# Running a graph layer's feature pass inside the last steps of its edge pass

## The chip, the cores and the metric

One core of a Trainium2 chip. The metric is the device time of one execution in microseconds (us), the median over repeated runs; a profile of one execution gives the rows. The engines are TensorE (PE; its weight loads are PEld), VectorE (DVE), ScalarE (ACT), GpSimd (POOL) and SyncE (SP), which here only issues transfers. Each has its own instruction stream, and they meet through semaphores.

## The reference, cut to what matters

A graph of 3125 nodes with 128 features and 100000 edges, sorted by their destination, runs through four blocks: mean aggregation (2 layers), a gated recurrent update, this one, and attention (3 layers). Each block adds its result to its input and normalizes. The change is in the third block:

```python
vn = broadcast(vn_emb)                          # one virtual node
h = x
for l in range(3):
    h_in = h + vn
    edge_emb = edge_attr @ conv_edge_w[l] + conv_edge_b[l]
    msg = relu(h_in[src] + edge_emb)
    agg = segment_sum(msg, dst)
    z = h_in + agg
    z = relu(z @ conv_w1[l] + conv_b1[l]) @ conv_w2[l] + conv_b2[l]   # 128 -> 256 -> 128
    z = z * (bn_gamma[l] * inv) + bn_beta[l]
    if l < 2:
        z = relu(z)
    z = z + h_in
    if l < 2:                                   # the virtual node's own two layers
        vt = sum(h_in) + vn
        m = relu((vt @ vn_w1[l] + vn_b1[l]) * (vn_g1[l] * inv) + vn_be1[l])
        m = relu((m @ vn_w2[l] + vn_b2[l]) * (vn_g2[l] * inv) + vn_be2[l])
        vn = vn + m
    h = z
```

All arithmetic is in float32.

## The kernel before

The nodes are padded to 3200, 25 tiles of 128. The edges are cut into 196 groups of 512. A **step** pairs one group with one tile; a group whose edges reach over a tile's end is taken once for each tile, so there are 196 + 25 - 1 = 220 steps (0 to 219), and step s belongs to group g and tile t with s = g + t. Tile t is therefore complete for certain once step 195 + t is done, whatever the data are. About four groups belong to each of the last tiles, and some forty to the first.

The third block is called gin in the code. It has three **passes** (l = 0, 1, 2), each an edge pass and a feature pass behind it.

In the edge pass of layer l:

- GpSimd gathers the source rows of each group out of a table in DRAM, four indirect transfers of 128 rows a group (L543), into a ring of eight buffers. It takes the groups in pairs. It waits until TensorE has used up the group that was in the buffer eight groups before (semaphore "projected"), and tells the others with "landed" once a group is there.
- SP loads the edge data of a step (L451), four steps ahead.
- TensorE multiplies the edge data by the edge weights (`project`, L910), adds the gathered rows by a product with the identity (`add_rows`, L918), and, after ScalarE's ReLU, sums the messages by destination with a product by a one-hot matrix (`scatter`, L806). In the first pass alone it also turns the one-hot matrix (L935), which ScalarE copies (L683) and SP stores for a later block.
- ScalarE applies the ReLU (`rectify`, L678), VectorE makes the one-hot matrix of the next step (L1076) and adds the sums of the step to `agg` (L1290).

In TensorE's stream the order of a step s is: projection of s+1, scatter of s, added rows of s+1. `walk` writes out the first 12 steps and runs the others in a loop of two turns of 104 steps (`rounds=13` times 8).

The feature pass follows when all 220 steps are done, over seven pieces of columns (six of 512 nodes and one of 128): VectorE adds `agg` and the features `ht` (L1319), TensorE makes the two halves of the first layer and then the second layer (all in the helper's line L798), ScalarE empties each (L616), VectorE adds the residual and the virtual node (L1322, or L1325 in the last layer). For the next pass TensorE transposes the 25 tiles (L784), ScalarE copies them (L614), and SP stores seven pieces into the one table `node_table` (L385). GpSimd begins the next pass when all seven have landed. Ahead of the feature pass of l < 2 the virtual node goes through its two layers, four products with one column and their evictions (L942, L699, L947, L703, L1317). After the third pass the result is transposed and normalized (VectorE L1327 and on), and the attention block begins with a table of its own.

The order across engines is set by two kinds of semaphore: `turn`, which counts whole stages in the order that `stages()` lists, and `piece[p]`, which counts stages of one piece of columns. Stages of the feature pass wait by piece.

## Time and profile before

| | |
|---|---|
| median of 3 runs | 11209.69 us |
| lowest and highest run | 11181.58 and 11210.72 us |
| the profiled execution's own time | 11203.72 us |
| its span, first to last instruction | 11201.9 us |
| mean granted TensorE clock | 0.796 |
| the three edge passes with their feature passes | about 2000 to 5894 us of the span |

The profiled execution is one run; sums made from its rows stand against its own time. The page gives the busy time of each engine over the span; the table by stretch does the same for parts of it; the order of time lists instructions with start, duration, engine, line, operation, how many were merged, and in square brackets how long the engine stood idle before and what ended that. An entry SPq is the issue of a transfer, and "issue" is time in which the profile shows nothing that the engine waited for.

### The profile page before, as it was taken

Reading aid. Unit: us, or ns where it says so; the run is one execution under the profiler, and the core shown is the slowest. Engines: PE = TensorE matmul, PEld = TensorE weight load, DVE = VectorE, ACT = ScalarE, POOL = GpSimd, SP = SyncE. Lnnn points to the kernel's source line nnn. Section 1 sums busy time; section 2 is a strip of 40 time slices with the busy share of each in tenths; the row PEclk is TensorE's granted clock in tenths of the full one; section 3 lists DMA queues with packets and bytes.
Section 4 is the critical chain, followed back from the end, with each engine's and each line's share of the span. In section 5 each row is a group of like instructions: output and inputs, shape, how many; then the busy total and the mean of one; then the engine's idle time right before and its main releaser. Section 6 shows DMA issues by size and latency. Waiting matters only on the chain.

```text
span 11201.9 us, 174392 instructions
## 1 busy us (share of the span) xinstructions
PE 7487.5 (67%) x43333; PEld 4918.1 (44%) x43334; DVE 5111.4 (46%) x14634; ACT 3374.1 (30%) x10389; POOL 4643.1 (41%) x5386
## 2 busy tenths in 40 slices
PE   5999999567765666556665566665656665666665
PEld 2444598344443333333333444444444443444443
DVE  5888731211111111111115556666555666555667
ACT  1001220111120111111114445555444555444444
POOL 0000000566546666466554444443444443444442
PEclk9999999778877778777787777777777777777777
DMA  1001285222221111111112222221222221222221
GB/s 36 18 35 47 118 333 183 63 69 72 69 65 48 49 47 48 44 49 47 46 42 55 58 58 58 58 57 52 59 57 57 58 58 53 59 58 60 58 59 49
DMA packets 501741, 731.50 MB, mean 65 GB/s; under 512 B 128746, under 2 KB 406593, under 8 KB 485012
## 3 DMA queue, kind: packets, MB, share of 16 engines
q1 hardware_dynamic: 350484, 414.14, 11.2%
q0 software_dynamic: 150528, 308.58, 10.5%
q8 instruction: 343, 5.62, 0.2%
q14 instruction: 386, 3.16, 0.1%
HBM read 597.78 MB, written 124.32 MB: 64 GB/s over the span
## 4 chain that ended last, share of the span: by engine, by line
PE 24%; issue 18%; another core or an unknown queue 14%; DVE 13%; DVEq 2%; ACT 0%; DMA 0%; SPq 0%; POOL 0%; ACTq 0%; POOLq 0%
PE ps L806 5%; PE ps L982 4%; PE ps L918 4%; PE ps L910 4%; PE ps L985 3%; DVE ps L1428 2%; PE ps L993 2%; PE ps L1019 1%; DVE hr L1465 1%; DVE w L1417 1%; DVE w L1433 1%; DVE scanned L1423 1%; DVE sval L1410 1%; DVE mdif L1404 1%
## 5 line engine op out<-in xcount | busy, mean ns | idle before, releaser
L543 POOL DMA_INDIRECT rows_and_onehots<-node_table,idx x4704 | 4511.3, 959 | 2494.0 <-issue 1368.2
L806 PE MATMUL ps<-rows_and_onehots,w 128*128 128x128 f32 x5280 | 921.6, 330 | 1374.6 <-issue 1318.5
L538 POOL COPY idx<-src_g 128x8 int32 (+1 forms) x594 | 114.0, 192 | 3902.4 <-DMA node_table<-hr 2327.6
L806 PEld LDWEIGHTS ps<-rows_and_onehots,w 128*128 128x128 f32 x5280 | 830.1, 235 | 1880.7 <-issue 1768.6
L1290 DVE TENSOR_TENSOR agg<-agg,ps 128x128 f32 x660 | 189.5, 287 | 3027.3 <-remote 2036.4
L678 ACT ACTIVATE w<-ps 128x512 f32<-128x512 f32 x663 | 395.8, 597 | 3308.1 <-remote 1983.2
L1019 PE MATMUL ps<-ident,scanned 20*128 20x20 f32 (+1 forms) x1332 | 328.9, 322 | 1352.5 <-DVE scanned L1423 982.2
L1417 DVE TENSOR_TENSOR w<-rows_and_onehots,ps 128x512 f32<-128x512 f32 x669 | 458.7, 686 | 1644.9 <-remote 1451.2
L982 PE MATMUL ps<-w_L_gnn_We,hr 128*128 128x512 f32 x1344 | 1078.6, 896 | 97.8 <-issue 45.1
L985 PEld LDWEIGHTS ps<-xrb,w 128*128 128x128 bf16 x8064 | 704.2, 123 | 606.0 <-issue 606.0
L993 PE MATMUL ps<-hr,rows_and_onehots 128*128 128x132 f32 (+1 forms) x5280 | 920.7, 327 | 2.2 <-DVE hr L1465 2.2
L1019 PEld LDWEIGHTS ps<-ident,scanned 20*128 20x128 f32 (+1 forms) x1332 | 260.6, 243 | 1470.2 <-DVE scanned L1423 1025.4
L918 PE MATMUL ps<-rows_and_onehots,ident 128*128 x1326 | 868.8, 744 | 7.3 <-issue 5.0
L755 ACT ACTIVATE hr<-iota_d,dloc 128x128 f32<-128x128 f32 x2724 | 860.0, 386 | 13.0 <-remote 6.6
L993 PEld LDWEIGHTS ps<-hr,rows_and_onehots 128*128 128x128 f32 x5280 | 793.9, 228 | 2.7 <-DVE hr L1465 2.7
L910 PE MATMUL ps<-w_L_conv_edge,ea 65*128 65x512 f32 x1326 | 770.8, 666 | 29.0 <-DMA ea<-in_ea 24.8
L985 PE MATMUL ps<-xrb,w 128*128 x8064 | 764.9, 263 | 0.0
L824 PE MATMUL ps<-w,xrb 128*128 128x512 bf16 x3080 | 614.9, 357 | 104.5 <-DVE w L1183 104.5
L745 ACT ACTIVATE scl<-mdif 128x4 f32<-128x4 f32 (+1 forms) x660 | 133.2, 202 | 1555.3 <-DVE mdif L1404 1187.2
L1076 DVE TENSOR_TENSOR rows_and_onehots<-dloc,ps 128x512 f32<-128x512 f32 x663 | 451.7, 682 | 156.9 <-issue 155.9
L737 ACT ACTIVATE agg<-agg,scl x1980 | 501.9, 317 | 16.3 <-DVE agg L1459 13.4
L824 PEld LDWEIGHTS ps<-w,xrb 128*128 128x128 bf16 x3080 | 284.0, 98 | 419.3 <-issue 109.0
(227 smaller groups left out, 11269.6 us busy)
## 6 DMA issues: line engine op xcount, KB each, us to landing
w<-turned_onehots_bf SPq DMA_DIRECT2D x672, 128.0 KB
rows_and_onehots<-node_table,idx POOLq DMA_INDIRECT x4704
hr<-in_ea SPq DMA_DIRECT2D x672, 64.0 KB
w<-adjacency_turned SPq DMA_DIRECT2D x26, 1600.0 KB, 7.1
adjacency<-rows_and_onehots SPq DMA_DIRECT2D x25, 1600.0 KB, 5.2
adjacency_turned<-rows_and_onehots SPq DMA_DIRECT2D x25, 1600.0 KB, 13.0
rows_and_onehots<-adjacency_turned SPq DMA_DIRECT2D x24, 1600.0 KB, 7.6
turned_onehots_bf<-w SPq DMA_DIRECT2D x224, 128.0 KB
```

The lines of the kernel that those rows point to most:

```text
L543: pool.indirect_dma_start(out=G[q][:, (i % CH) * D:(i % CH + 1) * D], out_offset=None, in_=table[:, :], in_offset=bass.IndirectOffsetOnAxi ...
L737: m = act.activation(w, w, ACT.Identity, scale=scl[u % 2][:, h:h + 1])
L755: act.activation(far[:, c * P:(c + 1) * P], iota_d[:, :], ACT.Abs, scale=-1.0, bias=dloc[:, bass.ds((s + AHEAD) * CH + c, 1)]).then_inc(S[ ...
L806: m = pe.matmul(bank(u % 2, P), rows[u][:, c * D:(c + 1) * D], OH[u][:, c * P:(c + 1) * P], start=(c == 0), stop=(c == CH - 1))
L824: m = pe.matmul(to, TARGETS[u % 2][:, c * P:(c + 1) * P], of, start=(isinstance(s, int) and s == 0 and c == 0), stop=(c == CH - 1), skip_g ...
L910: pe.matmul(bank(2 + u % 2), ea1[u % 4][:, :], W["L2_conv_edge"][:, l * CH * D:(l + 1) * CH * D], start=True, stop=False)
L918: pe.matmul(bank(2 + u % 2), ident[:, :], Gall[:, bass.ds(at, CH * D)], start=False, stop=True).then_inc(S["projected"], 1)
L982: pe.matmul(term[u % 2], ea4[u], W[f"L3_gnn_We{l}"][:, :], start=True, stop=False)
L985: m = pe.matmul(term[u % 2][:, c * D:(c + 1) * D], OHTB[u][:, c * P:(c + 1) * P], right[k], start=False, stop=(c == CH - 1 and k == 2))
L993: m = pe.matmul(sums, OH[u][:, c * P:(c + 1) * P], WT[u % 2][:, c * H * (C + 1):(c + 1) * H * (C + 1)], start=(c == 0), stop=(c == CH - 1))
L1019: pe.matmul(scan_back, scanned[0:KH + CH, :], ident[0:KH + CH, 0:KH + CH], start=True, stop=True).then_inc(S["scan_back"], 1)
L1417: dve.tensor_tensor(msg[u % 2], rows_of_step(u), term[u % 2], ALU.add).then_inc(S["summed"], 1)
```

## The change

The feature pass is taken out of the place behind the edge pass and done piece by piece in its last steps.

- `walk` gets a parameter `tail`: the last 32 steps are written out one by one behind the loop, which now has two turns of 88 steps (`rounds=11`).
- Piece p is finished at step `DONE[p]`: 198, 202, 206, 210, 214, 218, and 219 for the piece of 128. `finished_tiles(s)` gives, for a step, the pieces and how many steps ago each was finished (`at`). At 0 VectorE adds `agg` and `ht`; at 1, 2, 3 TensorE and ScalarE make the first half, the other half and the second layer; at 3 VectorE adds the residual; at 4 TensorE transposes and ScalarE copies. Each engine does its part at the end of its step's body. What is left after step 219 runs on for up to five more rounds of `finish_tiles`.
- The virtual node goes into steps 190 to 194.
- The features of a piece go through one PSUM bank (bank 6; the piece of 128 uses bank 4), and the intermediate results lie in `xr` and `hr` in place of `w1`, `w2` and `hr`.
- SP stores the first four pieces after its loads of steps 207, 211, 215 and 219, and the other three behind the last load. There are two tables in DRAM, used in turn by the passes.
- New semaphores (`END`) take the place of `turn` and `piece` for these stages.

The diff, cut:

```diff
+TAIL = 32
+DONE = [GROUPS - 1 + (c + w) // P - 1 for c, w in COLS]
+VIRTUAL = STEPS - TAIL + 2
-        table = nc.dram_tensor("node_table", (NP, D), F32, kind="Internal").ap()
+        tables = [nc.dram_tensor(f"node_table{i}", (NP, D), F32, kind="Internal").ap() for i in range(2)]
+        TABLE_OF = {name: tables[k % 2] for k, name in enumerate(PASS_TABLES)}
-        def walk(eng, body, ahead=0, rounds=1, each_turn=None):
+        def walk(eng, body, ahead=0, rounds=1, each_turn=None, tail=0):
...
-            with eng.Fori(0, (STEPS - PEEL) // span) as j:
+            with eng.Fori(0, (STEPS - PEEL - tail) // span) as j:
...
+            for s in range(STEPS - tail, STEPS):
+                body(s, s % RING)
+        def finished_tiles(s):
+            for p, (c, w) in enumerate(COLS):
+                yield p, s - DONE[p], slice(c, c + w), bank(6 if w == 512 else 4, w)
+        def first_half(p, w):
+            return xr[:, NP + p % 3 * 512:NP + p % 3 * 512 + w]
... SP
-                with sp.Fori(1, NSG // RING) as j:
+                last = NSG - 3 * RING if stores else NSG
+                with sp.Fori(1, last // RING) as j:
                     for u in range(RING):
                         load(j * RING + u, u)
+                for s in range(last, NSG):
+                    load(s, s % RING)
+                    stores(s)
...
+                def early_rows(s, l=l, store_rows=store_rows):
+                    for p, done in enumerate(DONE[:4]):
+                        if l < 2 and s == done + 9:
+                            store_rows(p)
... behind the pass's last loads (and, in the first pass, the last stores of turned one-hots)
+                if l < 2:
+                    for p in range(4, len(COLS)):
+                        store_rows(p)
... ScalarE
+                def finish_tiles(s, S=S, l=l):
+                    for p, at, cs, made in finished_tiles(s):
+                        for k in range(2):
+                            if at == 1 + k:
+                                act.wait_ge(END[f"up_{k}"], l * len(COLS) + p + 1)
+                                act.activation(first_half(p, cs.stop - cs.start) if k == 0 else hr[:, cs], made, ACT.Relu,
+                                               bias=W["col_L2_gnn_conv_b1"][:, 2 * l + k:2 * l + k + 1]
+                                               ).then_inc(END[f"up_{k}_out"], 1)
+                        if at == 3:
+                            act.wait_ge(END["down"], l * len(COLS) + p + 1)
+                            act.activation(xr[:, cs], made, ACT.Relu if l < 2 else ACT.Identity, scale=bnv[:, 2 * l:2 * l + 1],
+                                           bias=bnv[:, 2 * l + 1:2 * l + 2]).then_inc(END["down_out"], 1)
+                        if at == 4 and l < 2:
+                            act.wait_ge(END["turned"], l * len(COLS) + p + 1)
+                            act.copy(hr[:, cs], made).then_inc(END["rows_out"], 1)
...
                     rectify(s + 1, (u + 1) % RING)
                     if copies and on(s - 1):
                         copy_turned(s - 1, u - 1)
+                    if isinstance(s, int):
+                        virtual_node(s)
+                        finish_tiles(s)
...
-                walk(act, body, rounds=13)
+                walk(act, body, rounds=11, tail=TAIL)
                 if l == 0:
                     copy_turned(STEPS - 1, STEPS - 1)
                     for i in range(2):
                         act.wait_ge(onehots_stored[i], ALL_STORED[i])
+                for s in range(STEPS, STEPS + 4):
+                    finish_tiles(s)
... TensorE
+                def finish_tiles(s, S=S, l=l, up=up, down=down):
+                    for p, at, cs, made in finished_tiles(s):
+                        if at == 1:
+                            pe.wait_ge(END["finished"], l * len(COLS) + p + 1)
+                            if cs.stop == NP:
+                                if l == 0:
+                                    pe.wait_ge(onehots_copied, STEPS)
+                            elif p > 0:
+                                pe.wait_ge(END["rows_out" if l < 2 else "down_out"], l * len(COLS) + p)
+                            elif l < 2:
+                                pe.wait_ge(END["virtual_down_out"], l + 1)
+                            pe.matmul(made, up[0], xr[:, cs], start=True, stop=True).then_inc(END["up_0"], 1)
+                        if at == 2:
+                            pe.wait_ge(END["up_0_out"], l * len(COLS) + p + 1)
+                            pe.matmul(made, up[1], xr[:, cs], start=True, stop=True).then_inc(END["up_1"], 1)
+                        if at == 3:
+                            pe.wait_ge(END["up_1_out"], l * len(COLS) + p + 1)
+                            pe.matmul(made, down[0], first_half(p, cs.stop - cs.start), start=True, stop=False)
+                            pe.matmul(made, down[1], hr[:, cs], start=False, stop=True).then_inc(END["down"], 1)
+                        if at == 4 and l < 2:
+                            pe.wait_ge(END["residual"], l * len(COLS) + p + 1)
+                            for i, t in enumerate(range(cs.start // P, cs.stop // P)):
+                                m = pe.transpose(made[:, i * P:(i + 1) * P], ht[:, t * P:(t + 1) * P], ident[:, :])
+                            m.then_inc(END["turned"], 1)
...
-                walk(pe, body, rounds=13)
+                walk(pe, body, rounds=11, tail=TAIL)
+                for s in range(STEPS, STEPS + 5):
+                    finish_tiles(s)
-            transpose_all("gin transpose", w1)
+            transpose_all("gin transpose", xr)
... VectorE
+                def finish_tiles(s, S=S, l=l):
+                    if l < 2 and s == VIRTUAL + 4:
+                        dve.wait_ge(END["virtual_down_out"], l + 1)
+                        dve.tensor_tensor(vn[:, :], vn[:, :], vt[:, :], ALU.add).then_inc(END["virtual_node"], 1)
+                    for p, at, cs, _ in finished_tiles(s):
+                        if at == 0:
+                            dve.wait_ge(S["added"], s + 1)
+                            dve.tensor_tensor(xr[:, cs], agg[:, cs], ht[:, cs], ALU.add).then_inc(END["finished"], 1)
+                        if at == 3:
+                            dve.wait_ge(END["down_out"], l * len(COLS) + p + 1)
+                            if l < 2:
+                                dve.wait_ge(END["virtual_node"], l + 1)
+                                dve.scalar_tensor_tensor(out=ht[:, cs], in0=xr[:, cs], scalar=vn[:, 0:1], in1=ht[:, cs],
+                                                         op0=ALU.add, op1=ALU.add).then_inc(END["residual"], 1)
+                            else:
+                                dve.tensor_tensor(xr[:, cs], xr[:, cs], ht[:, cs], ALU.add).then_inc(END["residual"], 1)
...
                     load_steps(s + 1, (u + 1) % RING)
                     one_hot(s + 1, (u + 1) % RING, S)
                     add_sums(s, u, S)
-                walk(dve, body, rounds=13)
+                    if isinstance(s, int):
+                        finish_tiles(s)
+                walk(dve, body, rounds=11, tail=TAIL)
+                for s in range(STEPS, STEPS + 4):
+                    finish_tiles(s)
+                dve.wait_ge(END["residual"], (l + 1) * len(COLS))
```

The stages of the feature pass and of the virtual node that stood behind `walk` on each engine are removed with it.

## Rows read from the trace of the kernel before

**Rows 1.** The page, busy time of each engine over the span.

```profile
PE 7487.5 (67%) x43333; PEld 4918.1 (44%) x43334; DVE 5111.4 (46%) x14634; ACT 3374.1 (30%) x10389; POOL 4643.1 (41%) x5386
```

**Rows 2.** Busy times by stretch: length, engines with instructions, granted clock, DMA share, GB/s.

```profile
1999.50:3246.30 1246.80, 854.42 (x3366) 541.87 (x3366) 194.09 (x422) 224.46 (x419) 760.46 (x881) 0.79 0.25 69
3246.30:3278.50 32.20, 31.50 (x154) 21.39 (x155) 9.40 (x21) 10.73 (x20) 0.00 (x0) 0.91 0.16 52
...
4538.30:4567.10 28.80, 28.02 (x118) 16.51 (x118) 9.40 (x21) 6.01 (x11) 0.00 (x0) 0.93 0.04 12
...
5840.00:5869.80 29.80, 28.98 (x118) 16.87 (x118) 9.40 (x21) 6.01 (x11) 0.00 (x0) 0.90 0.04 12
```

**Rows 3.** Order of time, last steps of the second pass: start, duration, engine, line.

```profile
4562.31 1.13 PE L806 MATMUL ps<-rows_and_onehots,w 128*128 128x128 f32 x8
4563.27 1.02 PE L918 MATMUL ps<-rows_and_onehots,ident 128*128 x2
...
4564.13 1.02 PE L910 MATMUL ps<-w_L_conv_edge,ea 65*128 65x512 f32 x2
4564.33 0.60 ACT L678 ACTIVATE w<-ps 128x512 f32<-128x512 f32 x1 [2.13 <-PE ps L918]
...
4565.03 1.13 PE L806 MATMUL ps<-rows_and_onehots,w 128*128 128x128 f32 x8
```

**Rows 4.** Order of time, behind the second pass's last step.

```profile
4570.41 3.90 DVE L1319 TENSOR_TENSOR w<-agg,ht 128x512 f32<-128x512 f32 x7
...
4577.45 0.69 ACT L616 ACTIVATE w<-ps,w_col_L_gnn_conv_b 128x512 f32<-128x512 f32 x1 [0.17 <-PE ps L798]
...
4586.54 0.78 ACT L616 ACTIVATE w<-ps,bnv 128x512 f32<-128x512 f32 x1 [1.06 <-PE ps L798]
...
4587.43 0.75 DVE L1322 SCALAR_TENSOR_TENSOR ht<-w,vn,ht 128x512 f32<-128x512 f32 x1 [13.12 <-ACT w L616]
...
4595.31 2.89 PE L784 MATMUL ps<-ident,ht 128*128 128x128 f32 x25
...
4596.09 3.18 ACT L614 COPY hr<-ps 128x512 f32<-128x512 f32 x7
...
4603.89 0.44 POOL L538 COPY idx<-src_g 128x8 int32<-128x8 int32 x2 [68.19 <-DMA node_table<-hr]
```

**Rows 5.** Chain of waits between second and third pass: start, length, what.

```profile
4571.25 23.80 PE ps L798 x52
...
4597.67 0.55 SPq L385
...
4600.86 2.98 DMA node_table<-hr
```

**Rows 6.** Order of time around the end of the first pass.

```profile
3276.92 1.05 PE L806 MATMUL ps<-rows_and_onehots,w 128*128 128x128 f32 x8
...
3284.18 0.59 ACT L699 ACTIVATE vm<-ps,vb,vs 128x1 f32<-128x1 f32 x2 [3.74 <-DMA turned_onehots_bf<-w]
...
3320.19 0.44 POOL L538 COPY idx<-src_g 128x8 int32<-128x8 int32 x2 [76.17 <-DMA node_table<-hr]
```

**Rows 7.** Order of time around the end of the third pass.

```profile
5840.74 2.05 PE L806 MATMUL ps<-rows_and_onehots,w 128*128 128x128 f32 x8 [7.26 <-issue]
...
5846.00 1.08 PE L806 MATMUL ps<-rows_and_onehots,w 128*128 128x128 f32 x8
...
5867.73 1.13 PE L806 MATMUL ps<-rows_and_onehots,w 128*128 128x128 f32 x8
...
5894.39 0.68 DVE L1327 TENSOR_TENSOR w<-ps,res 128x512 f32<-128x512 f32 x1
```

**Rows 8.** Order of time, a burst among the second pass's last gathers.

```profile
4512.27 0.60 ACT L678 ACTIVATE w<-ps 128x512 f32<-128x512 f32 x1 [9.53 <-remote]
...
4520.94 0.94 POOL L543 DMA_INDIRECT rows_and_onehots<-node_table,idx  x1 [2.99 <-PE ps L918]
```

**Rows 9.** The gathers' line: duration min/median/max in ns, first and last start.

```profile
L543 POOL DMA_INDIRECT rows_and_onehots<-node_table,idx x4704: 938/944/1574, 1999.5 to 11097.3; - x196
```

More of the change, by code:

```diff
@@ L88, in stages @@
     yield from pieces(("pe", "gru transpose"), ("act", "gru transposed"))
+    yield from pieces(("pe", "gin 0 rows"), ("act", "gin 0 rows out"))
     for l in range(3):
-        yield from pieces(("pe", f"gin {l} rows"), ("act", f"gin {l} rows out"))
         yield from whole(("dve", f"gin {l} edges"))
-        if l < 2:
-            yield from whole(("pe", f"gin {l} virtual up"), ("act", f"gin {l} virtual up out"),
-                             ("pe", f"gin {l} virtual down"), ("act", f"gin {l} virtual down out"),
-                             ("dve", f"gin {l} virtual node"))
-        yield from pieces(("dve", f"gin {l} add"), ("pe", f"gin {l} up 0"), ("act", f"gin {l} up 0 out"),
-                          ("pe", f"gin {l} up 1"), ("act", f"gin {l} up 1 out"), ("pe", f"gin {l} down"),
-                          ("act", f"gin {l} down out"), ("dve", f"gin {l} residual"))
     yield from pieces(("pe", "gin transpose"))
@@ L303, in build @@
         SUMS = ("sage 2 edges", "gru edges")
+        END = {k: sem(f"gin_{k}") for k in ("graph_sum", "virtual_up", "virtual_up_out", "virtual_down", "virtual_down_out",
+                                            "virtual_node", "finished", "up_0", "up_0_out", "up_1", "up_1_out", "down",
+                                            "down_out", "residual", "turned", "rows_out")}
         GIN = [sems(f"gin {l} edges", "projected", "rectified", rows=1) for l in range(3)]
@@ L683, in copy_turned, with virtual_node, body @@
                     act.copy(turned16[u % 2], bank(4 + u % 2)).then_inc(onehots_copied, 1)
-                def body(s, u, rectify=rectify, copies=l == 0):
+                def virtual_node(s, S=S, l=l):
+                    if l < 2 and s == VIRTUAL + 1:
+                        act.wait_ge(END["virtual_up"], l + 1)
+                        for k in range(2):
+                            v = act.activation(vm[:, k:k + 1], bank(6)[:, k:k + 1], ACT.Relu,
+                                               scale=vs1[:, 2 * l + k:2 * l + k + 1], bias=vb1[:, 2 * l + k:2 * l + k + 1])
+                        v.then_inc(END["virtual_up_out"], 1)
+                    if l < 2 and s == VIRTUAL + 3:
+                        act.wait_ge(END["virtual_down"], l + 1)
+                        act.activation(vt[:, :], bank(6)[:, 2:3], ACT.Relu, scale=vs2[:, l:l + 1],
+                                       bias=vb2[:, l:l + 1]).then_inc(END["virtual_down_out"], 1)
+                def finish_tiles(s, S=S, l=l):
+                    for p, at, cs, made in finished_tiles(s):
+                        for k in range(2):
+                            if at == 1 + k:
[10 more added lines that the diff above has]
+                            act.copy(hr[:, cs], made).then_inc(END["rows_out"], 1)
+                def body(s, u, rectify=rectify, copies=l == 0, virtual_node=virtual_node, finish_tiles=finish_tiles):
                     rectify(s + 1, (u + 1) % RING)
@@ L1314, in _ @@
                 finish(S)
-                if l < 2:
-                    stage(f"gin {l} virtual node")
-                    dve.tensor_tensor(vn[:, :], vn[:, :], vt[:, :], ALU.add).then_inc(turn, 1)
-                for p, cs, _ in pieces(f"gin {l} add"):
-                    dve.tensor_tensor(w1[:, cs], agg[:, cs], ht[:, cs], ALU.add).then_inc(piece[p], 1)
-                for p, cs, _ in pieces(f"gin {l} residual"):
-                    if l < 2:
-                        dve.scalar_tensor_tensor(out=ht[:, cs], in0=w1[:, cs], scalar=vn[:, 0:1], in1=ht[:, cs],
-                                                 op0=ALU.add, op1=ALU.add).then_inc(piece[p], 1)
-                    else:
-                        dve.tensor_tensor(w1[:, cs], w1[:, cs], ht[:, cs], ALU.add).then_inc(piece[p], 1)
             for p, cs, ts in pieces("gin norm stats"):
```

75 lines of the change are left out of this document (35 added, 40 removed).

## The prediction, made before the changed kernel ran

> **What bounds the kernel now.** I read the page first: over the whole span no engine is busy for more than 67% [rows 1], so the average names no bound and the change has to be priced in its own stages. The second view is the table of busy times by stretch [rows 2]. The reader is to see two kinds of stretch in it. In the body of a feature pass (first row) GpSimd is busy for 760 of 1247 us, in 784 gathers of 128 rows that each take 0.94 us and come at best 1.25 us apart, and TensorE has slack. From the last gathered rows to the last step (second to fourth row) GpSimd does nothing and TensorE is busy for 31.50 of 32.20, 28.02 of 28.80 and 28.98 of 29.80 us, at a granted clock of 0.90 to 0.93, that is nearly always at its upper level of 2.4 GHz: there TensorE is the bound, and each column added to it is paid.
>
> The third view is the order of time around the end of the second pass. One step goes from scatter to scatter in 2.72 us [rows 3]: scatter 0.96, rows added 0.86, projection 0.90, with no hole. After the last step the two layers run over all 25 tiles with nothing beside them, then the residual, the transposes, the copies and seven stores; only then does GpSimd begin the next pass, after 68.19 us of standing [rows 4]. The chain of waits agrees: 23.80 us of that gap are L798, the two layers [rows 5]. The next pass needs every row of the table (sources are random), so this gap is serial, and what shortens it shortens the kernel.
>
> **The gap that is removed.** I measure from the start of the last step's scatter to what must begin next. First pass: 3276.92 to GpSimd's list at 3320.19, 43.27 us [rows 6]. Second: 4565.03 to 4603.89, 38.86 us [rows 3, 4]. Third: 5867.73 to the first addition of the closing norm at 5894.39, 26.66 us [rows 7]. Together 108.79 us in the 3 passes.
>
> **What stays of it.** Six pieces of 512 nodes and one of 128 are finished at steps 198, 202, 206, 210, 214, 218 and 219 of 0 to 219. So the sixth (step 218) and seventh still run behind the last scatter. For the second pass, from that scatter: scatter and added rows 0.96 + 0.86 = 1.82; first layer half, 1.06 until ScalarE may read it (the time from L918 at 4563.27 to ScalarE at 4564.33), its ReLU 0.69; the other half 1.1 and 0.69; second layer, two products, 0.86 + 1.06, and 0.78 for its scale [rows 3, 4]. That is 8.1. Residual 0.75, four transposes 4/25 of 2.89 = 0.46 plus 0.2 to be seen, copy 4/25 of 3.18 = 0.51 [rows 4]: 10.1 with the hand-overs. The seventh piece, a quarter as wide, is interleaved one step later and ends about 1.5 behind: 11.7. Then one store, 0.55 to issue and 2.98 to land [rows 5]: 15.3 us until GpSimd starts. The stores of the fifth and sixth are issued earlier and hide under this. In the first pass ScalarE meets its wait for the turned one-hots' stores, 3.74 us [rows 6], between the piece's two halves instead of under the virtual node: +3.5, 18.8 us. In the third there are no transposes and no store, and the closing transposes start when VectorE has the last residual: 11.0 us. Sum 45.1. These products stand apart, so some will run at the lower level, 1.2 GHz, where L806 takes 2.05 instead of 1.08 [rows 7]; with all of them there the sum grows by 3.9 a pass. I take 1.5 a pass: 49.6. The gap term is 108.8 - 49.6 = 59.2 us, between 52 and 63.7.
>
> **What is put into the steps.** A product of 512 columns takes the 0.86 from L918 to L910 [rows 3]. A piece of 512 costs TensorE two for the first layer, two for the second and four transposes, 0.86 + 0.86 + 1.72 + 0.46 = 3.9 us at the upper level. The pieces meet two regimes.
> The last gathered rows let step 210 go. The fourth and fifth pieces lie wholly behind that, as do the third's transposes and perhaps its second layer: 7.8 + 0.5 to 2.2 us where TensorE has no hole [rows 2, 3]. I take 9.0 in the first two passes and 7.4 in the third, which has no transposes: 25.4 us, between 22 and 32 (its first steps are at the lower level).
> The first and second pieces run in gather steps. There TensorE works in bursts between waits (in one ScalarE waited 9.53 us until step 205's rows). But GpSimd's next four gathers wait for projection 207, two steps on, and it stood 2.99 us for that at 4520.94 [rows 8]. So what lies in that burst ahead of that projection, one half or one second layer (0.86 to 1.7 in the earlier burst, 1.72 to 3.4 in this one), delays the gathers; the rest has the waits as cover. I take 3.5 a pass, 10.5, between 0 (if it too is done while TensorE stands) and 15.3.
>
> **What I cost at nothing.** ScalarE's evictions follow step s's rectify and have 2.7 us until the next one, of which they need 0.69 to 0.78. VectorE's residual waits for the scaled second layer and holds up the one-hot queued behind it: about 5.3 us after the step's scatter, one-hot at 6.0, needed at 7.6 when the step is stretched by the product. Without that stretch, in two steps of 2.72, it would be 0.6 us late. The virtual node (7 tiny products' worth of hand-overs) goes to steps 190 to 194, under the gathers. SP's first four stores stand after its loads 207, 211, 215 and 219, nine steps behind the piece, when the rows are long there; queued behind them are loads of edge data four steps ahead. Were they late, one store's issue, 0.55, would be seen. The second table lets these stores run while the first is still being read; there is no extra traffic. GpSimd itself gains no instruction. For the early store beside the last gathers I keep 0 to 2 us a pass in the bounds.
>
> **Sum.** 59.2 - 25.4 - 10.5 = 23.3 us less. The profiled execution took 11203.72 us (span 11201.9, 1.8 around it): 11180.4, say **11180 us**, 0.21% below. That execution lies 6 us under the median shown, 11209.69, and inside the runs, 11181.58 to 11210.72. With every term at its good end: 63.7 - 22 = 41.7, 11162; at its bad end: 52 - 32 - 15.3 - 6 = -1, 11205.
>
> **Rivals.**
> *More cover.* The halves in the gather bursts are done while TensorE stands anyway, and the closing products stay at the upper level: 34 to 42 us, about 11166, faster. For it: TensorE waited over 9 us ahead of a burst [rows 8]. Against it: GpSimd's 2.99 us for a projection inside the burst.
> *VectorE holds up the gathers.* Per pass three additions (0.69) and two residuals (0.75) fall beside gathers, 3.6 us; if each stopped GpSimd for its whole length, 10.7 us in all would be lost: 11191. Against it: of 4704 gathers the longest took 1574 ns, the median 944 [rows 9], so no gather was ever lengthened by a whole 0.69 us. The rule behind this is in the Trainium skill, page "SBUF — State Buffer", section "SBUF: two separate sides": VectorE with two SBUF inputs and a GpSimd operation that reads SBUF exclude each other for a whole instruction. Both operands of these additions are in SBUF; by that rule the 11191 holds, by the row less than that.
> *Hand-overs show.* TensorE waits four times for each piece (sum, two evictions, residual); if each stopped it for 1 us in the tail (pieces four and five, 3 passes, 24 us), nothing would be gained: 11200 to 11205. For it: the one-hot margin above is 1.6 us. Against it: all other hand-overs are a whole step apart.
> *The tail loses its clock.* Stops between the inserted products let the clock fall in the last ten steps. A step at the lower level took 5.26 us (5840.74 to 5846.00, [rows 7]) against 2.72: 25 us in ten steps, 8 more for the pieces, 100 in three passes: 11280, slower. It turns slower by more than the bound below once some six of the ten steps run low. Against it: the inserts make TensorE busier, and the granted clock there is 0.90 to 0.93 now. The Trainium skill, page "TensorE: Matmul & The Clock Gate", Part 1, says that the throttled state is the default and activity releases it, which speaks for the forecast here.
>
> **How the numbers follow.** Forecast 0.50, more cover 0.29, VectorE 0.07, hand-overs 0.08, clock 0.06. A difference of under 0.3%, 34 us, is about what a measurement of this kernel cannot tell from no change. Faster by more: the cover case and the upper edge of the forecast, 0.31. Slower by more: the clock case and a little of the hand-overs, 0.07. Within: 0.62. The likeliest case alone spans 11168 to 11193; the range takes in the bounds of the terms and the spread of the runs shown: 11152 to 11208.
>
> **What would show it.** GpSimd's standing ahead of the second and third pass falls from 76.17 and 68.19 us to about 61 and 54 [rows 6, 4]; from last scatter to its list about 20 and 17 us; to the closing norm 12.5. Steps 211 to 218 take 3.5 to 4.5 us in three of four, not 2.72. GpSimd's wait in the burst at projection 207 grows from 2.99 to 4 to 6 us. L806 stays near 1.1 us in the tail. The prediction is wrong if the tail's steps grow by more than the products put into them, if the gather part of a pass (1247 us) changes by over 5 us, or if the closing pieces take over 20 us behind the last scatter in the second pass.

## The result, and the profile after

The kernel after took 11157.42 us (median of 6 runs, 11153.01 to 11170.81) against 11210.01 for the kernel before beside it (6 runs): a ratio of 0.9958, 95% interval [0.9945, 0.9970], 47 us by the ratio (34 to 62 by its interval). The same pair gave 0.9973 [0.9959, 0.9988] in a second group of runs and 0.9955 [0.9943, 0.9968] on another chip. So it is faster by 0.27 to 0.45%, where 0.21% was forecast; 11157 lies inside the range that was given and below the 11168 to 11193 of the likeliest case alone, and the first and third ratio fall into the case "faster by more" than 0.3%, which was given a chance of 0.31.

The profiled execution of the kernel after spans 11153.2 us at a mean granted clock of 0.796. `scatter` is now L857, `add_rows` L969, `project` L961, the gathers L573 and the lists L568; the first layer is L1002 and L1005, the second L1008 and L1009, their evictions L734 and L739, the residual L1402, the transposes L1013, their copy L743 and the stores L469.

First the end of the second pass in order of time, to be held against [rows 3, 4] (start, duration, engine, line):

```profile
4569.98 1.05 PE L857 MATMUL ps<-rows_and_onehots,w 128*128 128x128 f32 x8
...
4573.54 1.13 PE L1005 MATMUL ps<-xrb,w_L_gnn_conv_w 128*128 128x512 f32 x2 [0.78 <-ACT xrb L734]
...
4575.44 1.12 PE L1008 MATMUL ps<-xrb,w_L_gnn_conv_w 128*128 128x512 f32 x2 [0.56 <-ACT hr L734]
...
4578.28 0.75 DVE L1402 SCALAR_TENSOR_TENSOR ht<-xrb,vn,ht 128x512 f32<-128x512 f32 x1 [6.40 <-ACT xrb L739]
...
4581.53 0.27 ACT L743 COPY hr<-ps 128x128 f32<-128x128 f32 x1 [0.81 <-PE ps L1013]
...
4583.41 0.44 POOL L568 COPY idx<-src_g 128x8 int32<-128x8 int32 x2 [50.77 <-DMA node_table<-hr]
```

From the last scatter to GpSimd's list it is 13.43 us, where it was 38.86. The products stand apart (0.56 to 0.78 us of waiting before them) and still take 1.12 and 1.13, near the upper clock level (the granted clock of this close is 0.95). From the end of the last copy to the list it is 1.6 us; the chain of waits has 1.53 of that as the store:

```profile
4581.53 0.28 ACT hr L743
4581.81 0.02 issue
4581.82 1.53 DMA node_table<-hr
```

The end of the first pass, against [rows 6]:

```profile
3285.50 1.05 PE L857 MATMUL ps<-rows_and_onehots,w 128*128 128x128 f32 x8
...
3293.70 0.69 ACT L734 ACTIVATE hr<-ps,w_col_L_gnn_conv_b 128x512 f32<-128x512 f32 x1 [3.79 <-DMA turned_onehots_bf<-w]
...
3294.44 1.44 PE L1008 MATMUL ps<-xrb,w_L_gnn_conv_w 128*128 128x512 f32 x2 [3.60 <-ACT hr L734]
...
3295.67 1.91 PE L1009 MATMUL ps<-hr,w_L_gnn_conv_w 128*128 128x512 f32 x2
...
3303.57 0.44 POOL L568 COPY idx<-src_g 128x8 int32<-128x8 int32 x2 [55.50 <-DMA node_table<-hr]
```

Here it is 18.07 us: ScalarE meets its wait for the turned one-hots, 3.79 us, between the two halves, TensorE stands 3.60 for it, and L1009 then takes 1.91, the lower level (the granted clock of this close is 0.86). The third pass, against [rows 7], is 11.33:

```profile
5866.32 1.13 PE L857 MATMUL ps<-rows_and_onehots,w 128*128 128x128 f32 x8
...
5877.65 0.69 DVE L1424 TENSOR_TENSOR w<-ps,res 128x512 f32<-128x512 f32 x1 [1.15 <-PE ps L835]
```

Next the last steps of the second pass:

```profile
4544.81 1.05 PE L857 MATMUL ps<-rows_and_onehots,w 128*128 128x128 f32 x8
4548.28 1.05 PE L857 MATMUL ps<-rows_and_onehots,w 128*128 128x128 f32 x8
4552.61 1.05 PE L857 MATMUL ps<-rows_and_onehots,w 128*128 128x128 f32 x8
4555.66 1.05 PE L857 MATMUL ps<-rows_and_onehots,w 128*128 128x128 f32 x8
```

A step with one half in it takes 3.47, with the second layer 4.33, with the transposes 3.05; before it was 2.72. The first pass is otherwise, as its steps also turn the one-hot matrix: there a step took 3.05 before (from 3273.87 to the 3276.92 of [rows 6]), and now takes 3.91 with a half, 4.77 with the second layer and 3.49 with the transposes:

```profile
3273.87 1.06 PE L806 MATMUL ps<-rows_and_onehots,w 128*128 128x128 f32 x8
```

```profile
3253.34 1.05 PE L857 MATMUL ps<-rows_and_onehots,w 128*128 128x128 f32 x8
...
3257.25 1.05 PE L857 MATMUL ps<-rows_and_onehots,w 128*128 128x128 f32 x8
...
3261.16 1.05 PE L857 MATMUL ps<-rows_and_onehots,w 128*128 128x128 f32 x8
...
3265.93 1.05 PE L857 MATMUL ps<-rows_and_onehots,w 128*128 128x128 f32 x8
...
3269.42 1.05 PE L857 MATMUL ps<-rows_and_onehots,w 128*128 128x128 f32 x8
```

And the table of busy times by stretch, from the ReLU of step 210 to the last scatter of each pass (columns as in [rows 2]):

```profile
3248.61:3285.50 36.89, 36.89 (x177) 23.27 (x176) 12.80 (x25) 17.20 (x30) 0.00 (x0) 1.00 0.20 58
...
4534.86:4569.98 35.12, 34.42 (x136) 20.95 (x137) 13.18 (x26) 12.51 (x20) 0.00 (x0) 0.91 0.09 24
...
5832.78:5866.32 33.54, 32.84 (x125) 19.15 (x125) 12.70 (x26) 10.97 (x17) 0.00 (x0) 0.92 0.03 10
```

TensorE is idle for 0 to 0.7 us there, and the granted clock is 0.91 to 1.00, where it was 0.90 to 0.93. Cut in this way, every pass falls into a **gather part** (first list to the ReLU of step 210), a **tail** (to the last scatter) and a **close** (to the next list or norm). Two pairs of profiles, each before to after, summed over three passes:

| us | first pair | second pair | predicted |
|---|---|---|---|
| close | 108.79 to 42.83: -65.96 | 108.54 to 42.84: -65.70 | -59.2 |
| tail | 85.03 to 105.55: +20.52 | 84.40 to 106.10: +21.70 | +25.4 |
| gather part | 3701.67 to 3723.82: +22.15 | 3705.94 to 3727.42: +21.48 | +10.5 |
| the three passes | -23.29 | -22.52 | -23.3 |
| the rest of the span | -25.4 | +5.6 | 0 |

In these two pairs the close and the tail repeat within 1.2 us. The rest of the span runs the same instructions in both kernels, save that attention takes two tables in turn.

### The profile page after: what moved, and what is told of

It is laid out like the page before. It is cut to its first block, busy times and chain, and to the rows that moved or that the text cites. A ratio compares the mean times of both kernels' runs of the same rounds, so it can differ in the third digit from the quotient of the medians.

```text
span 11153.2 us, 173848 instructions
## 1 busy us (share of the span) xinstructions
PE 7475.7 (67%) x43333; PEld 4912.2 (44%) x43334; DVE 5112.9 (46%) x14634; ACT 3387.6 (30%) x10389; POOL 4662.4 (42%) x5386
## 4 chain that ended last, share of the span: by engine, by line
PE 47%; issue 22%; another core or an unknown queue 14%; DVE 14%; DVEq 2%; ACTq 0%; DMA 0%; ACT 0%; POOL 0%; SPq 0%; POOLq 0%
PE ps L875 11%; PE ps L857 7%; PE ps L969 6%; PE ps L961 5%; PE ps L1067 4%; PE ps L906 4%; PE ps L1070 3%; DVE ps L1525 2%; PE ps L1078 2%; PE ps L1104 1%; DVE hr L1562 1%; DVE w L1514 1%; PE ps L1031 1%; DVE w L1530 1%
## 5 line engine op out<-in xcount | busy, mean ns | idle before, releaser
L573 POOL DMA_INDIRECT rows_and_onehots<-node_table,idx x4704 | 4530.3, 963 | 2520.3 <-issue 1367.6
L857 PE MATMUL ps<-rows_and_onehots,w 128*128 128x128 f32 x5280 | 915.6, 328 | 1368.8 <-issue 1267.0
L568 POOL COPY idx<-src_g 128x8 int32 (+1 forms) x594 | 114.3, 192 | 3806.2 <-DMA node_table<-hr 2286.4
L857 PEld LDWEIGHTS ps<-rows_and_onehots,w 128*128 128x128 f32 x5280 | 830.6, 235 | 1865.7 <-issue 1699.4
L1067 PE MATMUL ps<-w_L_gnn_We,hr 128*128 128x512 f32 x1344 | 1078.5, 896 | 92.3 <-issue 49.6
L969 PE MATMUL ps<-rows_and_onehots,ident 128*128 x1326 | 860.3, 738 | 8.6 <-POOLq L583 4.9
L961 PE MATMUL ps<-w_L_conv_edge,ea 65*128 65x512 f32 x1326 | 768.1, 663 | 23.4 <-DMA ea<-in_ea 17.7
```

The source lines that it names most:

```text
L573: pool.indirect_dma_start(out=G[q][:, (i % CH) * D:(i % CH + 1) * D], out_offset=None, in_=table[:, :], in_offset=bass.IndirectOffsetOnAxi ...
L857: m = pe.matmul(bank(u % 2, P), rows[u][:, c * D:(c + 1) * D], OH[u][:, c * P:(c + 1) * P], start=(c == 0), stop=(c == CH - 1))
L961: pe.matmul(bank(2 + u % 2), ea1[u % 4][:, :], W["L2_conv_edge"][:, l * CH * D:(l + 1) * CH * D], start=True, stop=False)
L969: pe.matmul(bank(2 + u % 2), ident[:, :], Gall[:, bass.ds(at, CH * D)], start=False, stop=True).then_inc(S["projected"], 1)
L1067: pe.matmul(term[u % 2], ea4[u], W[f"L3_gnn_We{l}"][:, :], start=True, stop=False)
```

## The experiments

All are compared with the kernel before on the same chip. The first four ran together (before: 11220.96 us, 35 runs).

**Both kernels again.** No edit.

> The kernel before, unchanged, profiled a second time. It tells how far a stage's length varies between two executions of one program. Variation theory (the 32 us that the attention block is shorter in the changed kernel's profile are chance): the three attention passes, 1772, 1765 and 1739 us from list to list and end, come out otherwise by 10 to 20 us each, and the gather parts of the three feature passes (1247, 1218, 1236 us) by as much. Rival, code or tables: each repeats within 5 us, and the ratio is 1.000.

> The changed kernel, unchanged, profiled a second time and timed again. Variation theory: the attention passes (1750, 1754, 1739 us) move by 10 to 20 us, and the ratio to before comes out nearer to the 0.998 of my sum. Rival, code or tables: they repeat within 5 us, and the ratio is again about 0.9955. Either way the parts that the change touches repeat: 18, 13.4 and 11.3 us from the last scatter to the next list or norm.

Before: 1.0009 [0.9996, 1.0023]. After: 11178.82 us, 0.9973 [0.9959, 0.9988], the second pair of the table. The attention block, from its first list to the end, took 5276.6 us in the first profile of before and 5243.5 in that of after; in this pair 5265.2 and 5268.3. The same program of after thus moves by 25 us there, and the 33 us by which the first profiles differ are not shown to be of the change.

**Two tables alone.** The kernel before with

```diff
-        table = nc.dram_tensor("node_table", (NP, D), F32, kind="Internal").ap()
+        tables = [nc.dram_tensor(f"node_table{i}", (NP, D), F32, kind="Internal").ap() for i in range(2)]
```

and the passes taking them in turn.

> The kernel before with the two tables in DRAM alone, used in turn by all six gathering passes; the feature pass stays behind the edge pass. Table theory (a table that is not rewritten while it was just read makes the attention passes shorter): 20 to 32 us less, ratio 0.997 to 0.998, all of it in the attention block. Rivals (code position, variation, my sum): no change, ratio 1.000.

1.0006 [0.9992, 1.0020], closes of 43.57, 38.85 and 26.66 us, and 5265.8 for the attention block: nothing.

**The last 32 steps written out, nothing moved.**

```diff
-                walk(pe, body, rounds=13)
+                walk(pe, body, rounds=11, tail=32)
```

on TensorE, ScalarE and VectorE, and SP's last 24 loads.

> The kernel before with the last 32 steps of the feature passes written out on ScalarE, TensorE and VectorE, and the last 24 loads on SP, nothing moved: only the length of the loops and the place of all later instructions change. Code theory: the attention block is 20 to 32 us shorter, ratio 0.997 to 0.998. Rivals (tables, variation): within 5 us, ratio 1.000.

0.9992 [0.9979, 1.0005]: nothing in the time. Its profiled execution was a long one (11230.86 us, its median 11202.01). One row of it matters below:

```profile
4535.15 0.94 POOL L548 DMA_INDIRECT rows_and_onehots<-node_table,idx  x1 [8.33 <-PE ps L923]
```

The next four ran on another chip (before: 11333.87 us, 15 runs).

**The tail's products twice.**

```diff
+                            if p in (3, 4):
+                                pe.matmul(made, up[0], xr[:, cs], start=True, stop=True)
                             pe.matmul(made, up[0], xr[:, cs], start=True, stop=True).then_inc(END["up_0"], 1)
...
```

and likewise the other three products.

> The kernel after the change, but TensorE makes each of the four products of the fourth and fifth pieces (the two halves and the two products of the second layer) twice, the second time over the first in the same bank, so that the result is the same. My theory is that the last steps are bound by TensorE and that the stretch of a step is the product put into it: two pieces of four products of 0.86 us more, +6.9 us a pass from the ReLU of step 210 to the last scatter (35.1 to about 42 us in the second pass), +20.6 us in all, against the kernel after the change near 11180 to 11200. The rival that the hand-overs (waits of TensorE for ScalarE's evictions and VectorE's sums) stretch the steps leaves room in them: under +3 us a pass, under 9 in all.

0.9970 [0.9956, 0.9984] against 0.9951 [0.9935, 0.9968] for the kernel at the end of this group: about 21 us more, with intervals that overlap; the profiles settle it. The table by stretch, here and in that kernel, second pass:

```profile
4545.70:4586.70 41.00, 40.31 (x153) 23.29 (x153) 13.18 (x26) 12.37 (x20) 0.00 (x0) 0.96 0.08 21
```

```profile
4543.32:4578.18 34.86, 34.16 (x137) 20.88 (x138) 13.18 (x26) 12.48 (x20) 0.00 (x0) 0.92 0.09 24
```

The three tails are 45.33, 41.00 and 39.99, together 126.32 against 104.20: 22.1 us for 20.6 put in. TensorE binds the tail; waiting for hand-overs leaves no room in it.

**The bursts' products twice.** The same edit for pieces 0 and 1.

> The kernel after the change, but TensorE makes each of the four products of the first and second pieces twice, in the steps that run beside the gathers. My theory of the gather bursts: what lies ahead of projections 202 and 207, one half of the first piece and one second layer of the second, delays the next gathers, the rest is covered by TensorE's waits: GpSimd's wait at projection 207 grows by 1.7 to 3.4 us and that at 202 by 0 to 1.7, about +3.5 us a pass and +10 in all. The rival of more cover: both waits stay as they are, 0 in all. The rival that there is no cover at all: +6.9 us a pass, +20.6 in all. The stretch from the ReLU of step 210 to the last scatter stays at 34 to 38 us in every case.

0.9953 [0.9935, 0.9971]: no difference from 0.9951, but intervals of this width hold 0 and 10 us and nearly 20. The waits did not settle it either: at projection 207 they were 4.28, 6.03 and 7.76 us, in the kernel without the edit 4.26, 7.88 and 8.12. Nor did the gather parts: 3755.07 together, against 3748.37 in that kernel and 3731.41 in the one with the tail's products twice. These two run the same instructions there and lie 17 us apart, so a single profile of a gather part is uncertain by that much.

**Every piece four steps later.**

```diff
-DONE = [GROUPS - 1 + (c + w) // P - 1 for c, w in COLS]
+LATER = 4
+DONE = [GROUPS - 1 + (c + w) // P - 1 + LATER for c, w in COLS]
```

with four more rounds behind the last step, and the fourth piece's store there too.

> The kernel after the change, with every piece taken up four steps later, so that one piece of 512 nodes more falls behind the last step (the first three pieces' rows are stored beside the loads, the other four behind the last). TensorE's work in the last ten steps and in the bursts stays the same in size. My theory is that a piece in the steps costs its products alone (3.4 to 3.9 us) or less, and one behind them a whole chain of product, eviction, product, eviction, product, eviction, residual, transposes, copy, 8 to 10 us: from last scatter to the next pass's list 18.1 and 13.4 become 27 and 22 us, the closing norm's 11.3 becomes 18 to 19, and the time is 24 to 28 us over that of the kernel after the change, close to that of the kernel before. The rival that only TensorE's work counts, wherever it stands: +3.9 us a pass, some 11 in all.

0.9993 [0.9982, 1.0003]: the gain is gone. The closes are 31.17, 22.26 and 19.31, 29.9 us over those of the kernel after in its first profile. In order of time in the second pass, the additional piece begins when the piece ahead of it has been copied, and each of its steps waits for the one before:

```profile
4601.07 0.58 ACT L744 COPY hr<-ps 128x512 f32<-128x512 f32 x1 [1.53 <-PE ps L1014]
4601.80 1.10 PE L1003 MATMUL ps<-xrb,w_L_gnn_conv_w 128*128 128x512 f32 x2 [0.77 <-ACT hr L744]
4602.93 0.69 ACT L735 ACTIVATE xrb<-ps,w_col_L_gnn_conv_b 128x512 f32<-128x512 f32 x1 [1.28 <-PE ps L1003]
...
4609.22 0.66 PE L1014 MATMUL ps<-ident,ht 128*128 128x128 f32 x4 [1.44 <-DVE ht L1403]
```

Behind the steps a piece of 512 nodes costs 8.0 to 13.1 us (the most in the first pass, with its wait for the turned one-hots), in the tail 3.4 to 3.9 for its products and transposes: it is the chain, not TensorE's work, that makes the place dear.

**The wait for the turned one-hots behind the last pieces.**

```diff
                 if l == 0:
                     copy_turned(STEPS - 1, STEPS - 1)
-                    for i in range(2):
-                        act.wait_ge(onehots_stored[i], ALL_STORED[i])
                 for s in range(STEPS, STEPS + 4):
                     finish_tiles(s)
+                if l == 0:
+                    for i in range(2):
+                        act.wait_ge(onehots_stored[i], ALL_STORED[i])
```

> The kernel after the change, with ScalarE's wait for the stored turned one-hots of the first pass put behind the last pieces in place of ahead of them (the buffers it guards are not written by these). My theory, by which this wait stands in the chain at the end of the first pass, expects 18.1 us from last scatter to the next list to become 14 to 15, as in the second pass, and the time 3.5 us less, below what the runs can tell. The rival that the chain waits there for the sixth and seventh pieces anyway leaves 18 us as it is.

0.9951 [0.9935, 0.9968]. The close of the first pass is 13.85 us, 4.2 less than in the kernel after and 4.6 and 4.9 less than in the two kernels of this group with the products doubled (18.45 and 18.77), which have the wait in its old place; ScalarE now has no wait between the halves:

```profile
3293.25 1.05 PE L858 MATMUL ps<-rows_and_onehots,w 128*128 128x128 f32 x8
```

```profile
3298.40 0.69 ACT L734 ACTIVATE hr<-ps,w_col_L_gnn_conv_b 128x512 f32<-128x512 f32 x1 [0.74 <-PE ps L1006]
```

```profile
3307.10 0.44 POOL L568 COPY idx<-src_g 128x8 int32<-128x8 int32 x2 [51.64 <-DMA node_table<-hr]
```

This is the version to keep. That it beats the kernel after rests on this stretch alone; the two were not timed on one chip, and the runs could not tell 4 us.

The last four ran on a third chip (before: 11356.49 us, 17 runs).

**The kernel after a third time.**

> The kernel after the change once more, on the chip of the next three kernels, as what they are compared with. Its terms were so far: last scatter to what begins next 18.1, 13.4 and 11.3 us in the three passes; from the ReLU of step 210 to the last scatter 37, 35 and 34 us; both theories of the gather bursts expect these again, and a time 0.2 to 0.5% under the kernel before.

0.9955 [0.9943, 0.9968]; closes 19.69, 13.56 and 11.32, tails 40.41, 34.12 and 33.20, gather parts together 3747.15. In the first pass the third piece's second layer stood behind the ReLU of step 210 here and ran at the lower level (2.08 and 1.92 us), ahead of it in the first profile: that tail is longer by 3.5 us for it. Its wait at projection 207 in the second pass was 2.73 us.

**The bursts' products left out.**

```diff
-                            pe.matmul(made, up[0], xr[:, cs], start=True, stop=True).then_inc(END["up_0"], 1)
+                            n = cs.stop - cs.start if p > 1 or p == l == 0 else 1
+                            pe.matmul(made[:, 0:n], up[0], xr[:, cs.start:cs.start + n], start=True, stop=True).then_inc(END["up_0"], 1)
...
```

and likewise the other products. This leaves out 511 of 512 columns in 23 of the 24 products, so the features of these two pieces are not computed.

> The kernel after the change with TensorE's layer products of the first and second pieces cut to one column (all but one of 24, which is left whole); so these pieces are not computed, while their sums, evictions, transposes and stores remain. It asks what the products beside the gathers cost. My term for them, 3.5 us a pass, expects the time 10 us under the run of the kernel after the change beside it, and the three stretches from a pass's first list to the ReLU of step 210 10 us shorter together. The rival of more cover expects no difference. The rival that the products are paid whole expects 20 us.

0.9946 [0.9932, 0.9959], 10 us under the run before it, which is the control of this group; gather parts 3742.75, 4.4 under. Neither figure alone excludes 0.

**The bursts' products four times.** Three more copies of each product of pieces 0 and 1.

> The kernel after the change, but TensorE makes each of the four products of the first and second pieces four times over the same bank, 24 products of 512 columns more in a pass, 20.6 us of TensorE's time at the upper clock, in steps 199 to 205; the result is the same. My term (half of what is put there lies ahead of a projection for which GpSimd waits) expects 10.3 us a pass, 31 in all, against the run of the kernel after the change beside it. The rival of more cover expects under 5 a pass, under 15 in all. The rival that they are paid whole: 62 in all. The stretch behind the ReLU of step 210 stays the same in every case.

0.9992 [0.9980, 1.0004], 42 us over the control; the intervals leave some 20 on either side. The gather parts are 3775.74 together, 28.6 over it. GpSimd's wait at projection 207 is 8.93, 15.36 and 15.35 us, in the control 4.80, 2.73 and 3.88: 28.2 more in three passes. In the second pass:

```profile
4539.15 1.75 PE L1013 MATMUL ps<-xrb,w_L_gnn_conv_w 128*128 128x512 f32 x2 [4.16 <-ACT hr L734]
...
4546.96 1.02 PE L1016 MATMUL ps<-hr,w_L_gnn_conv_w 128*128 128x512 f32 x2
...
4551.39 0.94 POOL L573 DMA_INDIRECT rows_and_onehots<-node_table,idx  x1 [15.36 <-PE ps L969]
```

The second layer of the second piece, four times over, stands ahead of the added rows for which GpSimd waits. Of 61.8 us put in (more where they ran at the lower level, as the first one here with 1.75), 28.6 show, 46%. That they show is clear of the 17 us between two profiles of one gather part; the share is not settled by it, and may be a fifth or three quarters.

**One table, all stores behind the last load.**

```diff
-        tables = [nc.dram_tensor(f"node_table{i}", (NP, D), F32, kind="Internal").ap() for i in range(2)]
+        tables = [nc.dram_tensor(f"node_table{i}", (NP, D), F32, kind="Internal").ap() for i in range(1)]
...
-                    for p, done in enumerate(DONE[:4]):
+                    for p, done in enumerate(DONE[:0]):
...
-                    for p in range(4, len(COLS)):
+                    for p in range(len(COLS)):
```

> The kernel after the change with one table in DRAM again and all seven stores of a pass behind its last loads, none beside the gathers. I costed the stores at nothing: six of the seven are issued while TensorE still finishes the last pieces, 0.55 us each to issue, so the time from last scatter to the next list stays at 18 and 13.4 us (0 to 2 us more in each), and the gather part is the same. The rival that the early stores are what the second table buys expects the stores to show behind the last piece, 3 to 4 us in each of the two passes; the rival that an early store beside the gathers costs something expects the gather parts to be shorter by up to 2 us a pass.

0.9952 [0.9938, 0.9965]; closes 19.68, 13.42 and 11.32, gather parts 3746.53: as in the control. Neither the early stores nor the second table shows a gain or a cost.

## Why the prediction was right or wrong

**The gap.** The mechanism was right and the term too small, 59.2 for 65.8. Of the 49.6 us that were to stay, 42.8 did. Two terms were mis-sized. The closing store was priced at 3.53 (issue and landing); from the last copy's end it takes 1.6, and 13.43 is the predicted 15.3 less this 1.9. The 2.98 of landing was that of the last of seven stores issued in a row, 1.64 MB; now one of 64 KB is left behind the last copy. That this is the reason was not tested by itself. And the 1.5 us a pass for products at the lower clock was needed only behind the 3.79 us wait of the first pass (L1009 at 1.91); the second and third pass have 1.12 and 1.13. GpSimd's standing fell to 55.50 and 50.77, not 61 and 54.

**The tail.** The mechanism was right, the term too large, 25.4 for 21. Two steps failed. The first is "with no hole". In the chain of waits a step's scatter takes 1.00 of the 2.72 before and 0.89 after: before, it begins right behind its own ReLU (4564.93 to 4565.03 in [rows 3]); after, the ReLU is done under the insert.

```profile
4562.43 1.00 PE ps L806 x8
```

```profile
4548.44 0.89 PE ps L857 x8
```

Each insert first fills these 0.11. So a piece costs 0.75 + 0.75 + 1.61 + 0.33 = 3.44 over four steps of the second pass and 3.11 in the third, which has no transposes. In the first pass the turning leaves no such hole, and a piece costs 0.86 + 0.86 + 1.72 + 0.44 = 3.88, as priced. That makes 20.9 us for the fourth and fifth pieces of the three passes, where 22.5 was added up.

The second is the third piece's share, priced at 1.2, 1.2 and 0.5 us. In this profile its second layer begins ahead of the ReLU of step 210 in all three passes. The first step of the tail grows by 1.52 us in the second pass, for the transposes, and shrinks by 0.35 in the third. In the first pass the second layer delays the scatter of step 210 by 0.54, but TensorE comes out of it at the upper level, and the first step takes 3.49 us with the transposes in it, where it took 5.51 without them. So the share sums to -0.3 us: with 20.9 for the pieces that is the 20.52 by which the tails of the first pair grew.

**The gather bursts.** The mechanism, products that stand ahead of a projection and delay the gathers behind it, is seen in the run with them fourfold. Its size is not settled: 46% of 20.6 us is 9.5, near the 10.5 that was given, but leaving the products out gave back only 4.4 us of gather parts, and both figures carry the 17 us above. What was to show the term in the profile did not serve. The wait at 207 grew from 2.99 to 4.93, as predicted, but it was 8.33 with nothing put in, and 2.73 in the third profile of the kernel after. This wait moves from profile to profile by more than the products do.

**What was called wrong beforehand.** The gather part was not to change by over 5 us a pass. It did: by -4.2, +13.2 and +13.2 in the first pair, by +8.7, +3.8 and +9.0 in the second. So this part of the prediction failed by its own sign. The two pairs agree on some 22 us, twice what was priced. But of the first six profiles the four without moved work lie at 3701.7, 3705.9, 3706.3 (two tables) and 3716.2 (steps written out, an execution that was long elsewhere too), the two with it at 3723.8 and 3727.4: the difference is anything from 8 to 26 us. Whether what the products do not explain is of the change or of the profiled executions stays open; those of before lie 6 and 22 us under their own medians, which would make them look short.

So the agreement of -23 us in the three passes of the profiles with the forecast of -23.3 is luck: the close and the tail came out better than priced by 6.6 and 4.3 us, the gather part worse by 11 to 12. Close, tail and 9.5 for the bursts make -65.8 + 21.1 + 9.5 = -35.2, and the ratios give -47, -30 and -51, with 34 to 62, 13 to 46 and 36 to 65 by their intervals.

**The rivals.** More cover was half right: the closes do stay near the upper clock (save behind the wait), but the products beside the gathers, put there fourfold, are not all hidden. Its 11166 is nearer to the first result than 11180, by the closes alone. Hand-overs that show, and a tail that loses its clock, both fell: steps grow by no more than the products put into them, at 0.91 to 1.00, and doubled products make the clock no lower (0.96 in the second pass).

**VectorE against the gathers** fell as a price, not as a mechanism. In the stretches beside the moved work (some 70 us of each pass) five gathers took over 1.0 us, and none in the same stretches of before. Each of the five starts while an addition or a residual runs:

```profile
3206.03 0.75 DVE L1402 SCALAR_TENSOR_TENSOR ht<-xrb,vn,ht 128x512 f32<-128x512 f32 x1 [3.36 <-ACT xrb L739]
...
3207.61 0.69 DVE L1397 TENSOR_TENSOR xrb<-agg,ht 128x512 f32<-128x512 f32 x1
```

```profile
3206.31 1.29 POOL L573 DMA_INDIRECT rows_and_onehots<-node_table,idx  x1 [0.30 <-issue]
3207.91 1.22 POOL L573 DMA_INDIRECT rows_and_onehots<-node_table,idx  x1 [0.30 <-issue]
```

The five take 1.23, 1.29, 1.22, 1.12 and 1.07 against 0.95: 1.2 us in all, not 10.7. The exclusion that the Trainium skill states (page "SBUF — State Buffer", section "SBUF: two separate sides") is thus seen here for a gather that starts under VectorE's instruction; it pays what is left of that instruction and not its whole length, as the 10.7 had it. In the other order the trace does not show it: a VectorE instruction that begins under a gather keeps its time (0.69 at 4463.07, below). Of the fifteen inserts beside gathers, six fall into GpSimd's own waits, and four begin when a gather is under way and are over when the next one starts (one of them 0.03 us later).

## What to carry to other kernels

Work taken out of a serial gap is worth its chain of hand-overs, not its engine time: a piece cost 8 to 13 us behind the steps, 3.4 to 3.9 where TensorE was already the bound, and beside the gathers a part of its products that these runs could not size well. What the moved work costs in its new place is best found by putting several times as much there, since a few us vanish in runs that spread by 30; and the control should be profiled more than once, since one stage moved by 17 us between two profiles. A wait that was hidden under a removed stage must be looked for in the new chain and moved on as well.

## What the runs showed of the hardware

A gather of 0.95 us that starts under a VectorE instruction with both operands in SBUF ends later by the rest of that instruction less some 0.13: 0.47 of rest gave 0.34, 0.25 gave 0.12. Two gathers that began 0.03 and 0.09 us after such an instruction (third profile of the kernel after, at 4488.40 and 4538.53) kept their 0.95 and 0.94, and VectorE's instruction took 0.76 and 0.81, 0.07 and 0.06 more than elsewhere; one that began 0.04 after took 1.46 (one table, at 4490.35). A gather already under way is not lengthened, nor is VectorE's instruction:

```profile
4463.07 0.69 DVE L1397 TENSOR_TENSOR xrb<-agg,ht 128x512 f32<-128x512 f32 x1
```

```profile
4462.58 0.95 POOL L573 DMA_INDIRECT rows_and_onehots<-node_table,idx  x1 [0.30 <-issue]
```

The unchanged attention block took 5243.5 to 5285.3 us in the first six profiles, and 5356.1 to 5384.3 in the eight of the two later groups. On these groups' chips the kernel before took 1.0 and 1.2% longer than on the chip of the first group, at much the same mean clock (0.792 to 0.798 in all profiles).
